# Reordering the first tiles and three FFN steps of a layernorm, light-convolution and ternary-FFN kernel

**Trace summary.** One profiled execution on the slowest core, in us unless ns is written; L12 is line 12 of the kernel. 1 busy time (PEld: TensorE's weight loads), 2 busy tenths in 40 slices (PEclk: granted clock), 3 DMA queues, 4 the chain that ended last, 5 costly groups with the idle time before them and its releaser, 6 DMA issues.

```text
span 1429.5 us, 29109 instructions; the slowest of 8 cores (1416.6 to 1429.5 us)
## 1 busy us (share of the span) xinstructions
PE 1322.8 (93%) x9134; PEld 805.4 (56%) x9183; DVE 1058.2 (74%) x1992; ACT 830.3 (58%) x1215; POOL 493.8 (35%) x546
## 2 busy tenths in 40 slices
PE   3859998998898877999999999999999999999998
PEld 1324443444444455666666666666666666666653
DVE  6455655787776478778888887888888888878874
ACT  3327665488878665555555555555555555555540
POOL 5352322323321003253343333432433433425335
PEclk9879999999999999999999999999999999999999
DMA  9958999336974411122321431322223213312323
GB/s 277 322 192 258 318 317 294 141 104 221 308 241 163 141 52 25 45 61 68 82 61 46 91 75 45 68 74 69 61 55 95 61 46 86 79 46 60 75 60 88
DMA packets 86710, 177.63 MB, mean 124 GB/s; under 512 B 41592, under 2 KB 41736, under 8 KB 86560
## 3 DMA queue, kind: packets, MB, share of 16 engines
q1 hardware_dynamic: 63376, 96.88, 21.1%
q10 hardware_dynamic: 18368, 61.53, 14.1%
q0 software_dynamic: 4816, 17.37, 7.6%
HBM read 124.02 MB, written 42.81 MB: 117 GB/s over the span
## 4 chain that ended last, share of the span: by engine, by line
PE 66%; DMA 12%; issue 7%; DVE 5%; ACT 5%; POOL 3%; SPq 2%; ACTq 1%; DVEq 0%; POOLq 0%
PE bk L625 29%; PE bk L643 15%; PE bk L645 8%; PE bT L645 7%; DMA q<-fw2t 5%; DMA q<-fw1t 3%; DMA xr<-xin 2%; SPq L335 2%; DMA stg<-fw2t 1%; PE bk L550 1%; PE bk L608 1%; PE bk L609 1%; PE bk L548 1%; DMA scr_T<-stg 1%; ACT q L784 1%
## 5 line engine op out<-in xcount | busy, mean ns | idle before, releaser
L625 PE MATMUL bk<-nTw,q 128*128 128x258 bf16 x4096 | 496.5, 273 | 17.5 <-DVE y L1090 16.9
L815 ACT ACTIVATE tapA<-bk,cb_c,cw_c 128x256 f32<-128x256 f32 x512 | 286.9, 562 | 360.1 <-PE bk L625 329.5
L625 PEld LDWEIGHTS bk<-nTw,q 128*128 128x128 fp8e4 x4096 | 398.7, 98 | 119.1 <-issue 26.1
L643 PE MATMUL bk<-q,n2T 128*128 128x512 fp8e4 x1024 | 388.1, 379 | 1.7 <-DVE n2T L1140 1.6
L1083 DVE SCALAR_TENSOR_TENSOR tapA<-bk,cw_c,tapA 128x256 f32<-128x256 f32 x512 | 241.4, 480 | 158.1 <-ACT tapA L815 156.7
L509 POOL TENSOR_TENSOR qt<-h2a,s2b 128x1024 f32<-128x1024 f32 x64 | 158.4, 2480 | 370.6 <-ACT s2b L926 192.3
L509 POOL TENSOR_TENSOR qt<-h2b,s2b 128x1024 f32<-128x1024 f32 x64 | 158.4, 2486 | 254.0 <-DVE n2T L1140 159.7
L1090 DVE SCALAR_TENSOR_TENSOR y<-bk,cw_c,tapA 128x256 f32<-128x256 f32 x512 | 221.9, 474 | 0.1
L550 PE MATMUL bk<-W1s,xnT 128*128 128x512 bf16 x512 | 197.9, 386 | 5.1 <-issue 4.7
L645 PE MATMUL bk<-q,n2T 128*128 128x512 fp8e4 x512 | 194.0, 379 | 0.0
L645 PE MATMUL bT<-q,n2T 128*128 128x512 fp8e4 x512 | 194.0, 379 | 0.0
(11 more groups left out here) (110 smaller groups left out, 1439.9 us busy)
## 6 DMA issues: line engine op xcount, KB each, us to landing
stg<-fw2t ACTq DMA_DIRECT2D x40, 512.0 KB, 7.5
xr<-xin SPq DMA_DIRECT2D x33, 512.0 KB, 12.0
scr_r<-rt SPq DMA_DIRECT2D x32, 512.0 KB, 4.6
ro<-scr_r SPq DMA_DIRECT2D x32, 512.0 KB, 3.9
ro<-xin POOLq DMA_DIRECT2D x32, 512.0 KB, 5.7
out<-ro SPq DMA_DIRECT2D x32, 512.0 KB, 2.7
q<-fw1t ACTq DMA_DIRECT2D x31, 512.0 KB, 13.5
q<-fw2t ACTq DMA_DIRECT2D x24, 512.0 KB, 15.6
```

Of the source, the lines that this page charges most:

```text
L625: i = e.matmul(bank[:, 0:258], q1[:, kc * HID + hc * 128:kc * HID + (hc + 1) * 128], nTw[:, o:o + 258], start=(kc == 0), stop=(kc == KC - 1))
L643: e.matmul(b0[:, 0:512], lhs, q2[:, hc * D:hc * D + 512], start=(hc == 0), stop=(hc == HC - 1))
L815: e.activation(tapA[:, (k % 4) * WIN:(k % 4 + 1) * WIN], bank[:, 1:1 + WIN], Act.Identity, bias=cbc[:, hc:hc + 1], scale=cwc[:, hc * 3 + 1 ...
```

**Old kernel.**

| what | value |
|---|---|
| time, median of 3 runs | 1429.78 us (1428.87 to 1431.79) |
| the profiled execution: its time, span of its slowest core | 1431.08 us, 1429.5 us |
| spans of the 8 cores | 1416.6 to 1429.5 us |
| TensorE busy | 1322.8 us (93% of the span) |
| VectorE busy | 1058.2 us (74%) |
| ScalarE busy | 830.3 us (58%) |
| GpSimd busy | 493.8 us (35%) |
| maximum (L1105), 96 times | 131.7 us, 1372 ns each |
| left tap (L1083), 512 times | 241.4 us, 480 ns each |
| right tap (L1090), 512 times | 221.9 us, 474 ns each |

**Computes.**

```python
xn = layernorm(x)                                   # x: (4, 8192, 1024) f32
# light convolution
a, g = split(xn @ W1 + b1)                          # W1: 1024 x 2048
c = depthwise_conv15(a * sigmoid(g), softmax(w))    # 16 heads, 15 taps
attn = c @ W2 + b2                                  # W2: 1024 x 1024
# FFN with quantised activations and ternary weights
h = act_quant(xn) @ weight_quant(w1).T              # to 4096 features
h = silu(conv3_depthwise(h) + b)                    # 3 taps along the tokens
ffn = act_quant(h) @ weight_quant(w2).T             # act_quant: row maximum of |h|, /127, round
out = x + attn + ffn
```

**Patch.** Three parts. In the first tiles: b1 comes from the host already spread over the partitions that the bias matmul reads (`b1g`) and is split on VectorE, in place of twelve small row stores; loads, casts, layernorm pieces (`ln_b` is cut into `ln_b` and `ln_q`) and transpositions stand in another order. In the FFN: silu, absolute value and maximum stand one step later, and the fold behind the maximum of step 3 instead of ahead of step 4's work.

```diff
 def sp(e):                                   # SyncE, the DMA queue
...
-        for kc in range(KC):
+        for kc in range(KC - 2):
             w1_load(e, 1, kc)
         sp_x(e, 3)
-        e.wait_ge(p_set, 4)
-        e.dma_start(out=scr_n[120:128, :], in_=zrow[0:8, :]).then_inc(d_z, 16)
+        for kc in range(KC - 2, KC):
+            w1_load(e, 1, kc)
         e.wait_ge(v_f, 1)
         e.dma_start(out=scr_T.rearrange("(t c) -> t c", t=128), in_=Zs).then_inc(d_t1, 16)
         sp_x(e, 4)
+        e.wait_ge(p_set, 3)
+        e.dma_start(out=scr_n[120:128, :], in_=zrow[0:8, :]).then_inc(d_z, 16)
         sp_n(e, 0)
+        sp_n(e, 1)
+        sp_x(e, 5)
         for kc in range(4):
             w2_load(e, kc)
-        sp_n(e, 1)
+        sp_n(e, 2)
+        sp_x(e, 6)
         e.wait_ge(d_t1, 16)
         e.dma_start(out=Tz[:, 0:NH * TW - 1],
                     in_=scr_T[0:128 * (NH * TW - 1)].rearrange("(t c) -> t c", t=128)).then_inc(d_t2, 16)
-        sp_x(e, 5)
         for kc in range(4, KC):
             w2_load(e, kc)
-        sp_n(e, 2)
-        sp_x(e, 6)
 def pool(e):                                 # GpSimd
...
         pool_rstd(e, 0)
+        pool_xb(e, 0)
         pool_rstd(e, 1)
-        pool_xb(e, 0)
+        pool_xb(e, 1)
         pool_rstd(e, 2)
-        pool_xb(e, 1)
+        pool_xb(e, 2)
         pool_w1(e, 0)
-        pool_xb(e, 2)
         pool_w1(e, 2)
         pool_w1(e, 4)
+        pool_w1(e, 6)
         pool_rstd(e, 3)
-        pool_w1(e, 6)
+        pool_xb(e, 3)
...
 def pe(e):                                   # TensorE
...
-        pe_w1(e, 1, 0, range(0, 6))
+        pe_w1(e, 1, 0, range(0, 4))
         pe_tx(e, 2)
-        pe_w1(e, 1, 0, range(6, KC))
+        pe_w1(e, 1, 0, range(4, KC))
...
-        pe_tx(e, 3)
         pe_w1(e, 1, 1, range(0, KC))
         pe_bias_half(e, 1, 1)
+        pe_tx(e, 3)
 def act(e):                                  # ScalarE
...
-        e.wait_ge(v_bp, 1)
-        e.wait_ge(p_set, 2)
-        for i in range(3):
-            for q in range(4):
-                e.dma_start(out=brow[32 * q + i:32 * q + i + 1, :],
-                            in_=b1p[32 * q:32 * q + 32, 16 * i:16 * i + 16]).then_inc(d_br, 16)
...
-            if k >= 4 and k % 4 == 0 and k // 4 - 1 < STEPS // 4:
+            if k >= 4 and k % 4 == 1 and k // 4 - 1 < STEPS // 4:
                 act_silu(e, k // 4 - 1)
-            if k >= 4 and k % 4 == 1 and k // 4 - 1 < STEPS // 4:
+            if k >= 4 and k % 4 == 2 and k // 4 - 1 < STEPS // 4:
                 act_abs(e, k // 4 - 1)
 def dve(e):                                  # VectorE
...
-            if k >= 6 and (k - 6) % 4 == 0 and (k - 6) // 4 < STEPS // 4:
-                dve_max(e, (k - 6) // 4)
+            if k >= 7 and (k - 7) % 4 == 0 and (k - 7) // 4 < STEPS // 4:
+                dve_max(e, (k - 7) // 4)
             w, j = k // HC - 1, k % HC
-            if 0 <= w < NW and j == C_MX - 3:
+            if 0 <= w < NW and j == C_MX - 2:
                 dve_fold(e, w)
```

More of the change, by code:

```diff
@@ L126, in build_nc @@
     W1_h = ap("W1", [D, E2], F32, "ExternalInput")
-    b1_h = ap("b1r", [128, 16], F32, "ExternalInput")
+    b1_h = ap("b1g", [128, 514], F32, "ExternalInput")
     W2_h = ap("W2", [D, D], F32, "ExternalInput")
@@ L211, in build_nc @@
     fmx = rt[:, 240:256]
-    b1f = rt[:, 256:272]
-    b1m = rt[:, 272:288]
-    b1p = rt[:, 288:312].bitcast(BF16)
+    b1f = rt[:, 512:1024]
+    b1m = rt[:, 1024:1026]
+    b1h = rt[:, 1536:1792].bitcast(BF16)
     stgb = stg[:].bitcast(BF16)
@@ L224, in build_nc @@
     d_b1 = sem("d_b1_in")
-    d_br = sem("d_bias_rows")
     d_cw = sem("d_cw_consts")
@@ L467, in pool @@
         e.memset(onesb[:], 1.0).then_inc(p_set, 1)
-        e.memset(brow[:], 0.0).then_inc(p_set, 1)
         e.memset(Zs, 0.0).then_inc(p_set, 1)
@@ L484, in pool @@
         e.dma_start(out=cbc[:], in_=cb_h[:]).then_inc(d_cw, 16)
-        pool_xb(e, 3)
         pool_rstd(e, 4)
@@ L488, in pool @@
         pool_rstd(e, 5)
+        for kc in range(4):
+            pool_w2(e, kc)
         for p in range(3, NT):
+            if p + 2 < NT and p < 5:
+                pool_xb(e, p + 2)
+            if p == 3:
+                for kc in range(4, KC):
+                    pool_w2(e, kc)
             if p + 3 < NT:
                 pool_rstd(e, p + 3)
-            if p + 2 < NT:
+            if p + 2 < NT and p >= 5:
                 pool_xb(e, p + 2)
-            if p in (3, 4):
-                for kc in range(4 * (p - 3), 4 * (p - 2)):
-                    pool_w2(e, kc)
         e.wait_ge(v_r, 64)
@@ L557, in pe_bias_half @@
         if p == 0 and s == 0:
-            e.wait_ge(d_br, 192)
+            e.wait_ge(v_bp, 1)
             e.wait_ge(p_set, 1)
@@ L844, in act @@
         e.dma_start(out=idb[:], in_=idb_h[:]).then_inc(d_id, 16)
-        e.dma_start(out=b1f, in_=b1_h[:]).then_inc(d_b1, 16)
+        e.dma_start(out=rt[:, 512:1026], in_=b1_h[:]).then_inc(d_b1, 16)
         e.dma_start(out=fex, in_=csw_h[:]).then_inc(d_c, 16)
@@ L848, in act @@
             w1_load(e, 0, kc)
-        e.wait_ge(v_bp, 1)
-        e.wait_ge(p_set, 2)
-        for i in range(3):
-            for q in range(4):
-                e.dma_start(out=brow[32 * q + i:32 * q + i + 1, :],
-                            in_=b1p[32 * q:32 * q + 32, 16 * i:16 * i + 16]).then_inc(d_br, 16)
         e.wait_ge(v_fs, 1)
         e.activation(fex, fex, Act.Exp).then_inc(a_exp, 1)
-        act_w1(e, 0, (1, 3))
+        act_w1(e, 0, (1,))
         act_xT(e, 0)
-        act_w1(e, 0, (5, 7))
+        act_w1(e, 0, (3, 5))
         act_xT(e, 1)
+        act_w1(e, 0, (7,))
+        act_xT(e, 2)
         act_sig(e, 0, 0)
         act_sig(e, 1, 0)
-        act_xT(e, 2)
         act_w1(e, 1, (1, 3))
@@ L953, in dve_filter @@
         cw(e)
-        e.wait_ge(p_set, 3)
+        e.wait_ge(p_set, 2)
         e.tensor_mul(Zs.rearrange("p (a b) -> p a b", b=143)[:, :, 0:NK], f3,
@@ L958, in dve_b1_parts @@
     def dve_b1_parts(e):
-        hi, mid, lo = b1p[:, 0:16], b1p[:, 16:32], b1p[:, 32:48]
         e.wait_ge(d_b1, 16)
-        ch(e.tensor_copy(hi, b1f))
+        ch(e.tensor_copy(b1h, b1f))
         cw(e)
-        ch(e.tensor_copy(b1m, hi))
+        ch(e.scalar_tensor_tensor(b1f, b1h, b1m[:, 0:1], b1f, Alu.mult, Alu.add))
         cw(e)
-        ch(e.tensor_sub(b1f, b1f, b1m))
+        ch(e.tensor_copy(b1h, b1f))
         cw(e)
-        ch(e.tensor_copy(mid, b1f))
+        ch(e.scalar_tensor_tensor(b1f, b1h, b1m[:, 1:2], b1f, Alu.mult, Alu.add))
         cw(e)
[L970 to L974, removed]
+        e.tensor_copy(brow[:], b1f).then_inc(v_bp, 1)
     def dve_w1(e, s, ks):
@@ L998, in ln_b, with ln_q @@
                         Alu.subtract, Alu.mult).then_inc(v_xn, 1)
+    def ln_q(e, p):
+        c = (p % 4) * 24
         e.wait_ge(v_xn, p + 1)
@@ L1158, in dve @@
         dve_b1_parts(e)
-        ln_a(e, 1)
         dve_filter_shift(e)
         ln_b(e, 0)
+        ln_a(e, 1)
         dve_w1(e, 0, (0,))
+        ln_q(e, 0)
+        dve_w1(e, 0, (2,))
         ln_a(e, 2)
         ln_c(e, 0)
+        ln_b(e, 1)
+        dve_w1(e, 0, (4,))
+        ln_q(e, 1)
         dve_filter(e)
-        dve_w1(e, 0, (2, 4, 6))
-        ln_b(e, 1)
         ln_c(e, 1)
+        dve_w1(e, 0, (6,))
         ln_b(e, 2)
+        ln_q(e, 2)
         dve_glu(e, 0, 0)
@@ L1172, in dve @@
         dve_glu(e, 1, 0)
+        dve_glu(e, 2, 0)
         ln_a(e, 3)
-        dve_glu(e, 2, 0)
+        dve_glu(e, 0, 1)
         ln_b(e, 3)
+        ln_q(e, 3)
         ln_c(e, 3)
         ln_a(e, 4)
-        dve_glu(e, 0, 1)
+        dve_glu(e, 1, 1)
         ln_b(e, 4)
-        dve_glu(e, 1, 1)
+        ln_q(e, 4)
         ln_c(e, 4)
@@ L1186, in dve @@
             dve_glu(e, p - 1, 1)
-            if p + 3 < NT:
+            if p + 3 < NT and p >= 5:
                 ln_a(e, p + 3)
@@ L1197, in dve @@
                     ln_b(e, p + 2)
+                    ln_q(e, p + 2)
                 if is_w2(p):
@@ L1212, in dve @@
                 ln_c(e, p + 2)
+            if p < 5:
+                ln_a(e, p + 3)
             for kind, u in units[2:]:
@@ L1277, in prep_inputs @@
     fw2 = np.ascontiguousarray(np.asarray(L0_ffn_w2, np.float32))
-    b1r = np.ascontiguousarray(b1.reshape(128, 16))
+    b1g = np.zeros((128, 514), np.float32)
+    for q in range(4):
+        b1g[32 * q:32 * q + 3, 0:512] = b1.reshape(4, 512)[q]
+        b1g[32 * q + 1:32 * q + 3, 512] = -1.0
+        b1g[32 * q + 2, 513] = -1.0
     b2b = np.ascontiguousarray(np.broadcast_to(b2[None, :], (128, D)))
@@ L1307, in prep_inputs @@
             "xin": np.ascontiguousarray(xpad),
-            "W1": W1, "b1r": b1r, "W2": W2, "b2b": b2b,
+            "W1": W1, "b1g": b1g, "W2": W2, "b2b": b2b,
             "cswr": csw_rep(h == 1),
```

**Forecast.** The prediction took TensorE as starved for rows in the first 100 us and busy 419.77 of 420 us in the FFN. Sum: 1429.8 - 11 + 27 + 9 = 1455 us, range 1416 to 1474.

**After the run.** New time over old: 1.0109, so slower.

| | before | after |
|---|---|---|
| time, median of 4 runs | 1430.78 us (1428.87 to 1432.83) | 1446.48 us (1444.14 to 1448.60) |
| spans of the 8 cores, profiled execution | 1416.6 to 1429.5 us | 1434.5 to 1442.6 us |

The changed kernel is slower by 1.1%: ratio 1.0109, 95% interval 1.0087 to 1.0131, or 15.7 us. In the later runs, those of the experiments, many executions of the kernel before had two cores at a granted clock near 0.968 and about 20 us longer, and two executions of other kernels were longer still (1628.02 and 1515.91 us), so the ratios there have wide intervals and the stages are compared by the profiled executions, where every core had 0.984 to 0.994.

The account below looks back on a forecast made before the run.

Parts of the forecast that it names:

- slack: In the FFN, before the change: the right tap frees its bank about 0.25 us before the FFN1 step needing it.
- the moved maximum: In the FFN, on VectorE: the maximum, 1.37 us on average, enters the chain to the right tap that frees a bank.
- The stall at an output addition: In FFN groups with an output addition: about 0.9 us of TensorE stall in each of 30, 27 us.
- the absolute value in front of the second tap: In the FFN: the second tap of the pair must also wait for the absolute value, 1.05 us.
- The folds: In the FFN: 0.6 us lost at each of 15 folds, 9 us, as the fold's transposition meets the maximum late.
- The start: In the first 100 us: recovers 11 us of TensorE's 31.9 us wait for the bf16 copy of the normalised rows.
- The strongest counter-case: In the FFN: earlier last taps let slack swallow the moved maximum; start's gain of some 12 us stands alone: 1418 us; faster 0.28.

**Why the prediction was right, and where its sizes were off.**

The time lay in the range, slower as forecast: 15.7 us measured, about 25 us predicted. The mechanism was the forecast one; the terms of the sum were off in both directions, and it is partly luck that their total came out no further away.

**The main cause: a right-tap bank comes free too late where VectorE's maximum, output addition and rounding stand between two pairs of taps.** The prediction said that the FFN had no idle time to win, only slack to lose, and that the moved maximum would use it up. The trace of the changed kernel shows TensorE waiting 27.6 us (40 times) for the right tap after 600 us, where the list of the kernel before has no such wait; the chain from an FFN1 pair to the right tap that frees a bank grew from 7.16 to 8.28 us in a group with an output addition. With the output addition alone moved two steps later, and everything else of the change kept, the 15 windows in which FFN1 runs beside FFN2 shortened from 876.9 to 854.1 us. With the FFN's order put back and the new start kept they took 843.6 us, as in the kernel before (843.2).

**The stall at an output addition: forecast 0.9 us each, 27 us in all.** The wait shown is 0.89 us. By the starts of the FFN1 pairs the stall costs a little more: the pair of steps that it tears in two takes 4.53 us instead of 3.49, and the trace has this 28 times: 1.04 us each, 29 us in all. The arithmetic, an instruction's time put into a chain whose slack had been read from the timeline, held within a tenth. In the prediction's own terms, a maximum of 1.37 us less 0.25 us of slack, the stall would be 1.12 us, which is also what the chain grew by; why it put 0.9 there it does not say.

**Both parts of the chain count.** The prediction put the moved maximum and the absolute value in front of the second tap into one sum. Of the 1.12 us by which the chain grew, 0.51 lie ahead of the group's first pair of right taps, which the absolute value delays, and 0.61 between it and the second, where the maximum stands. With silu and absolute value put back and the maximum and the fold left late, the torn pair took 4.02 us, and the loss in the 15 windows, against the kernel with the new start alone, fell from 33.3 to 22.3 us. So about a third comes through ScalarE, an engine that is busy 58% of the span.

**The folds: forecast 0.6 us at each of 15, 9 us, because the transposition of the folded maximum would meet it late.** This term was too large, and its place was off. In the changed kernel no transposition waited after 600 us; the pair of FFN1 steps behind it did, 0.23 us for the same right tap, and took 4.10 us where it had taken 3.70. Two pairs later the kernel before takes 3.67 us (834.09 to 837.76) and the changed one 3.49, so 0.2 us a window remain, some 3 us in all. With the maximum and the fold put back and the absolute value left late, the pair behind the transposition took 3.71 us: the stall there comes from the late maximum and fold. Which of the two makes it is not shown, as no run moved the fold alone.

**The start: forecast 11 us of gain, out of 31.9 us of waiting for the first tiles' rows.** With the FFN's order put back, the new start gained 1424.8 - 1413.8 = 11.0 us in the median span of the cores. The prediction gave no working for its 11, so the close hit is an estimate that came out. The list of waits alone would have misled: the wait for the rows fell only from 31.9 to 26.1 us in the first 100 us, because one tile more passes in them (56 transposition matmuls instead of 48). The transposition of the seventh tile says it better: it started at 94.02 instead of 104.58 us, 10.6 us earlier, so nearly all of the gain was made by then. Which of the start's reorderings made it is not shown; no run took them apart.

**The step that was missing: the sum had no term for the first window.** While FFN2 does not run yet, TensorE is not the limit; it waits for VectorE's right taps there, 12.1 us in the kernel before. In this window the late maximum helps, as the taps no longer queue behind it: TensorE's wait for them fell to 6.3 us and the window shortened from 59.7 to 54.4 us; with the late maximum and fold alone to 55.4 us, with late silu and absolute value alone only to 59.3 us. These 5.3 us are the larger part of the difference between 25 and 15.7 us. The rest is 2.2 us of the start (13.2 us to the first FFN1 matmul in the changed kernel; with the new start alone it was 11.7, and the cores of one execution reach this mark 8 to 15 us apart, so these 2.2 us may be scatter) and 2.3 us of the 15 windows (33.7 us lost where 36 were forecast: the folds less, the output additions more).

**The strongest counter-case did not happen.** It was that silu would no longer delay the second tap of a pair, that the slack would swallow the moved maximum, and that the start's gain would stand alone. For that the chain to the end of the tap that frees the bank had to stay below 7.84 us, two FFN1 pairs of 3.49 us and about 0.86 us for one step; it came to 8.28 us plus 0.43 us for the tap, 0.87 us too much, and the wait is 0.89 us. Silu's delay did go, but the absolute value now delays the pair before, by 0.51 us.

**What to carry to other kernels.**

When the bounding engine hardly idles, price a reordering on the other engines by its deadline, not by their busy shares: write down when a buffer has to be free, follow the in-order queue from the instruction that starts the chain to the one that frees it, and compare. Look at the rare groups, where an extra instruction stands in the chain, rather than at the average group; here two of eight groups made 2.1 of the 2.3 us that a window lost. And follow every deadline in the group: with the maximum put back to its old place and the absolute value left late, a nearer deadline than the one thought of cost 114 us in the 15 windows (957.8 us, against 843.6 with both at their old places).

**What the runs showed of the hardware that was not expected.**

The maximum itself became faster: 1372 ns on average before, 1215 ns after. Duration min/median/max of its line, kernel before and changed kernel:

```profile
L1105 DVE TENSOR_TENSOR mx<-mx,ab x96: 1212/1217/2969, 512.2 to 1383.8; 128x1024 f32<-128x1024 f32 x96
```

```profile
L1101 DVE TENSOR_TENSOR mx<-mx,ab x96: 1211/1215/1218, 499.1 to 1396.3; 128x1024 f32<-128x1024 f32 x96
```

The median is the same; the long ones are gone. In the kernel before 43 of the 96 took longer than 1.25 us, and each of these overlaps a multiplication of GpSimd; the other 53 overlap none. One of them:

```profile
818.82 2.35 POOL L509 TENSOR_TENSOR qt<-h2a,s2b 128x1024 f32<-128x1024 f32 x1 [5.12 <-DVE n2T L1140]
...
820.67 1.58 DVE L1105 TENSOR_TENSOR mx<-mx,ab 128x1024 f32<-128x1024 f32 x1
```

GpSimd ended at 821.17 us; 1.22 us later it would be 822.39, and the maximum ended at 822.25, as if it had waited for GpSimd and then run at its usual pace. In the new order the maximum falls between two multiplications; with the FFN's order put back, 44 of the 96 were long again. The Trainium skill, page "SBUF — State Buffer", section "Who interferes with whom", says that a VectorE instruction with two SBUF inputs contends with a GpSimd instruction that reads SBUF, and that the order of issue decides which of them blocks; this trace agrees, to within 0.14 us, with the later one waiting. The 15 us of VectorE time that this saved (131.7 to 116.7 us) did not show as a gain: the 15 windows grew by 33.7 us all the same.
